# Relation sums kept per tile pair in a graph kernel, in place of a table of node-by-relation products

## The diff under test

The table of products is gone from the sorted-edges path (it stays on the general one). For each pair, DVE forms outer products of (source row) x (destination one-hot times logit), and PE multiplies them by the one-hot of the relation type, in f32: the result is, for each relation, feature and destination of the window, a sum over the pair's edges. Once per chunk, 16 f32 matmuls over the 90 relations apply the relation matrices. The indirect DMAs (still 14 per chunk) now fetch rows of 17 from a table of node features with the source logit; the destination logits of each window are broadcast by 13 small DMAs per chunk. The source one-hots have 2 classes in place of 4, so a tile takes 6 gather matmuls of 221 columns in place of 12 of about 102. All 28 pieces of the edge attributes are now reduced ahead of the norm (before: 16 there, 12 during the table).

```diff
-KC = 4
+KC = 2
...
+FILLS = ((6, 8), (8, 10), (10, 12), (12, 13), (0, 2), (2, 4), (4, 6))
+FILL_BANK = (3, 4, 5, 6, 3, 4, 5)
+OUT_BANK = 7
...
-            load_attr(range(0, RING))
-            for k, q in enumerate(W_PARTS):
-                sp.dma_start(w_stack[k * F:(k + 1) * F, :].rearrange("i (r w) -> i r w", w=YW)[:, :, 0:F],
-                             wp_tab.rearrange("(s r i) o -> s i r o", s=3, i=F)[q]).then_inc(s_w_in, 16)
-            load_attr(range(RING, ATTR_SPLIT + RING))
+            load_attr(range(0, ATTR_N))
...
+                for j in range(CW):
+                    sp.dma_start(dst_b[:, k, j, :], b_tab[bass.ds(at[j], W)].partition_broadcast(P)).then_inc(s_b3[k], 16)
...
                     pool.indirect_dma_start(
-                        mess[:, k, QT + j, F:MW], None, y_tab,
+                        x_rows[:, k, j, :], None, x2_tab,
                         bass.IndirectOffsetOnAxis(ap=di_st[:, k, j:j + 1], axis=0),
                     ).then_inc(s_r3[k], 16)
...
+            def copy_types(n, k):
...
+                act.copy(type_f[:, k, :, :], type_bf).then_inc(s_typec, 1)
+
+            def copy_fill(n, k, i):
...
+                act.copy(by_type[:, k, :, a:b, :], PS[FILL_BANK[i]][0:RELS, 0:(b - a) * W * F].rearrange(
+                    "r (w d i) -> r i w d", w=b - a, i=F)).then_inc(s_mc, 1)
...
+                    v.tensor_tensor(picked[:, w % 2], g4, m4.broadcast_to([P, G, FX, HC]), ALU.mult).then_inc(s_mask, 1)
...
+                    step(("x", w), v.tensor_reduce(x_src[:, w], picked[:, w % 2], AX.X, ALU.add))
...
+                    return v.tensor_tensor(
+                        outer[q][:, k, ws].rearrange("p w (d i) -> p w d i", i=F),
+                        got[:, :, q:q + 1, 0:F].broadcast_to([P, m, b - a, F]),
+                        loc_w[:, ws, q, a:b].rearrange("p w (d a) -> p w d a", a=1).broadcast_to([P, m, b - a, F]), ALU.mult)
...
+            def fill(n, k, i):
...
+                for j in range(a, b):
+                    for q, (d0, d1) in enumerate(PAIR_SPANS):
+                        at = (j - a) * W * F
+                        last = mm(PS[FILL_BANK[i]][0:RELS, at + d0 * F:at + d1 * F], type_f[:, k, G * j + q, :],
+                                  outer[q][:, k, j, :], start=(q == 0), stop=(q == G - 1), skip_group_check=True)
+                last.then_inc(s_m, 1)
+
+            def sum_chunk(n, k):
...
+                for i in range(F):
+                    h = 2 * F * (i % 4)
+                    last = mm(PS[OUT_BANK][h:h + 2 * F, 0:CW * W], w_out[:, i, :], by_type[:, k, i].rearrange("r w d -> r (w d)"),
+                              start=(i < 4), stop=(i >= F - 4), skip_group_check=True)
+                last.then_inc(s_scat, 1)
+
+            def gather_and_sum(n, k, here=True, ahead=True, filled=True, summed=True):
+
+                for w in range(PAIRS):
+                    if here:
+                        gather_window(n, k, PAIRS + w)
+                    if w == 0 and summed:
+                        sum_chunk(n - 2, k)
+                    if filled:
+                        fill(n - 1, 1 - k, w)
+                if filled:
+                    fill(n - 1, 1 - k, PAIRS)
+                for w in range(PAIRS):
+                    if ahead:
+                        gather_window(n + 1, 1 - k, w)
+                    if filled:
+                        fill(n - 1, 1 - k, PAIRS + 1 + w)
```

More of the change, by code:

```diff
@@ L51 @@
 QT, DT = QW * G, (CW - QW) * G
-KC = 4
+KC = 2
 HC = -(-NC // KC)
+NCP = KC * HC
+LOW = (KC * P).bit_length() - 1
 DSTS = NODES + W - 1
+PAIR_SPANS = ((0, 8), (2, 12))
+MCOLS = tuple(F * (b - a) for a, b in PAIR_SPANS)
+FILLS = ((6, 8), (8, 10), (10, 12), (12, 13), (0, 2), (2, 4), (4, 6))
+NF = len(FILLS)
+FILL_BANK = (3, 4, 5, 6, 3, 4, 5)
+FILL_BEFORE = (4, 5, 6, 3, 0, 1, 2)
+OUT_BANK = 7
 GA = 4
@@ L281, in build_gnn @@
[L281 to L284, removed]
+        cursor[0] = at_fast
+        sums = carve([P, DSTS])
+        x2_parts = carve([P, KC * 3 * FX * HC], BF16).rearrange("p (k s f h) -> p k s f h", k=KC, s=3, f=FX)
+        spread_dig = carve([P, 2 * QT * P], FP16).rearrange("p (k e) -> p k e", k=2)
@@ new lines, in build_gnn @@
+        mscale = carve([P, CW * G]).rearrange("p (w q) -> p w q", q=G)
+        factor = carve([P, CW * G * W]).rearrange("p (w q d) -> p w q d", q=G, d=W)
+        loc_w = carve([P, CW * G * W]).rearrange("p (w q d) -> p w q d", q=G, d=W)
+        type_bf = carve([P, CW * G * RELS], BF16).rearrange("p (t r) -> p t r", r=RELS)
+        type_f = carve([P, 2 * CW * G * RELS]).rearrange("p (k t r) -> p k t r", k=2, r=RELS)
+        outer = [carve([P, 2 * CW * n]).rearrange("p (k w n) -> p k w n", k=2, n=n) for n in MCOLS]
@@ L366, in build_gnn @@
         s_g = sem("window_gathered")
-        s_gc = sem("window_picked")
         s_w3 = sem("window_step")
-        s_sc = sem("message_scale")
-        s_r3 = [sem(f"y_rows_landed{k}") for k in range(2)]
-        s_msg = sem("messages_ready")
+        s_outer = sem("outer_products_ready")
+        s_r3 = [sem(f"x_rows_landed{k}") for k in range(2)]
+        s_b3 = [sem(f"dst_logits_landed{k}") for k in range(2)]
+        s_m = sem("sums_by_type")
+        s_mc = sem("sums_by_type_copied")
         s_scat = sem("chunk_summed")
+        s_ab = sem("node_logits_ready")
+        s_x2t = sem("x2_table_written")
+        s_bt = sem("dst_logit_table_written")
+        s_gen = sem("general_path_value")
         s_c3 = sem("sums_copied")
@@ L434, in _ @@
             sp.dma_start(xN[0:NODES - top, NC - 1, :], x[top:NODES, :]).then_inc(s_xc, 16)
[L436 to L446, removed]
+            sp.wait_ge(s_dig, 1)
+            sp.dma_start(rem_tab.rearrange("(b t e) -> t b e", t=P, e=P),
+                         low_digit.rearrange("p (b e) -> p b e", e=P)).then_inc(s_dig_out, 16)
+            sp.wait_ge(s_w32, 1)
+            sp.dma_start(w_tab.rearrange("(i r) o -> r i o", r=RELS), w_rel.rearrange("r (i o) -> r i o", i=F)).then_inc(s_t_out, 16)
+            sp.wait_ge(s_t_out, 16)
             def load_attr(pieces):
@@ L486, in spread_digits @@
                     sp.wait_ge(s_ohT, n - 1)
[L487 to L490, removed]
+                sp.dma_start(spread_dig[:, k, :], rem_tab[bass.ds(n * (CW * G * P), QT * P)].partition_broadcast(P)
+                             ).then_inc(s_bc[k], 16)
@@ new lines, in spread_dst_logits @@
+            def spread_dst_logits(n, k):
+                if not isinstance(n, int) or n >= 2:
+                    sp.wait_ge(s_outer, 2 * (n - 1))
+                _, at = nc.values_load_multi_w_load_instructions(
+                    first[0:1, bass.ds(n, 1), 0:CW].rearrange("a n w -> a (n w)"),
+                    engines=(mybir.EngineType.SP,), min_val=0, max_val=NODES - 1,
+                    skip_runtime_bounds_check_because="the flag is up only for node numbers")
+                for j in range(CW):
+                    sp.dma_start(dst_b[:, k, j, :], b_tab[bass.ds(at[j], W)].partition_broadcast(P)).then_inc(s_b3[k], 16)
@@ L492, in _, with chunk_inputs @@
+            def chunk_inputs(n, k):
+                spread_digits(n, k)
+                spread_dst_logits(n, k)
             with sp.If(even > 0):
                 spread_digits(0, 0)
[L494 to L501, removed]
@@ new lines, in _ @@
+                sp.wait_ge(s_bt, 16)
+                spread_dst_logits(0, 0)
+                spread_dst_logits(1, 1)
+                with sp.Fori(2, WCHUNKS - 1, 2) as n:
+                    chunk_inputs(n, 0)
+                    chunk_inputs(n + 1, 1)
+                chunk_inputs(WCHUNKS - 1, 0)
+            with sp.Else():
+                sp.wait_ge(s_split_t, 4)
+                for q in range(3):
+                    sp.dma_start(wp_tab.rearrange("(s r i) o -> s r i o", s=3, i=F)[q],
+                                 t_parts[:, q, :].rearrange("r (i o) -> r i o", i=F)).then_inc(s_t_out, 16)
+                sp.wait_ge(s_t_out, 16 * 4)
+                for k, q in enumerate(W_PARTS):
+                    sp.dma_start(w_stack[k * F:(k + 1) * F, :].rearrange("i (r w) -> i r w", w=YW)[:, :, 0:F],
+                                 wp_tab.rearrange("(s r i) o -> s i r o", s=3, i=F)[q]).then_inc(s_w_in, 16)
+                yv = y_tab.rearrange("(c p r) w -> c p (r w)", p=P, r=RELS)
+                for c in range(NC):
+                    sp.wait_ge(s_ya, c + 1)
+                    sp.wait_ge(s_yv, c + 1)
+                    sp.dma_start(yv[c], y_sb[:, c % 3, :]).then_inc(s_y_out[c % 3], 16)
@@ L583, in _ @@
             with pool.Else():
+                for k in range(3):
+                    pool.wait_ge(s_y_out[k], 16 * len(range(k, NC, 3)))
                 gathers(2, y_tab, YW)
@@ L780, in copy_sums @@
                     skip_runtime_bounds_check_because="the flag is up only for node numbers")
-                act.wait_ge(s_scat, n + 1)
-                for j in range(CW):
```

(196 more changed lines are left out.)

476 lines of the change are left out of this document (180 added, 296 removed).

## The program it belongs to

```python
W_rel = jnp.matmul(w_comp, V).reshape(num_rels, in_dim, out_dim)
h_src = h[src]
e = jnp.concatenate([h_src @ Ws.T, he @ Ws.T, h[dst] @ Ws.T], axis=1) @ Wa.T
msg = jnp.einsum('ei,eio->eo', h_src, W_rel[rel_type]) * e
h_out = jax.ops.segment_sum(msg, dst, num_segments=n_nodes)
...
x = _layernorm(x + h_out)
```

## The kernel as it stood

| stretch of the span (us) | PE busy | DVE busy | ACT busy | POOL busy | granted TensorE clock | DMA share |
|---|---|---|---|---|---|---|
| 260 to 400 (140) | 83.90 | 89.74 | 41.41 | 10.60 | 0.65 | 0.71 |
| 500 to 600 (100) | 87.85 | 94.48 | 39.22 | 74.68 | 0.86 | 0.23 |
| 800 to 900 (100) | 82.20 | 97.73 | 44.51 | 74.06 | 0.95 | 0.26 |
| 960 to 973 (13) | 1.27 | 6.45 | 0.23 | 0.00 | 0.50 | 0.14 |

### Profiler output for the unedited kernel

One profiled execution on the slowest core, in us unless ns is written; L12 is line 12 of the kernel. 1 busy time (PEld: TensorE's weight loads), 2 busy tenths in 40 slices (PEclk: granted clock), 3 DMA queues, 4 the chain that ended last, 5 costly groups with the idle time before them and its releaser, 6 DMA issues.

```text
span 973.0 us, 25106 instructions
## 1 busy us (share of the span) xinstructions
PE 722.3 (74%) x9051; PEld 564.4 (58%) x9051; DVE 841.9 (87%) x1504; ACT 412.4 (42%) x1340; POOL 424.6 (44%) x440
## 2 busy tenths in 40 slices
PE   2457677667882546897898897897988897897962
PEld 2344444444331113786787786786877786786852
DVE  4798999998356955999998989999999989999993
ACT  1365666665331324244343434444344434344331
POOL 1000000000000000777776777776777776777770
PEclk9999999999895555899897889899797889899795
DMA  4100000000962869222132122222222222222010
GB/s 87 26 1 2 1 1 1 1 1 1 44 133 83 325 250 357 48 70 45 39 66 44 39 46 64 40 49 61 39 64 47 39 53 56 39 59 52 7 8 11
DMA packets 56869, 58.34 MB, mean 60 GB/s; under 512 B 32432, under 2 KB 42334, under 8 KB 56820
## 3 DMA queue, kind: packets, MB, share of 16 engines
q1 hardware_dynamic: 40652, 53.39, 20.4%
q0 software_dynamic: 13888, 3.81, 5.9%
q10 hardware_dynamic: 2280, 0.52, 0.3%
HBM read 37.30 MB, written 20.38 MB: 59 GB/s over the span
## 4 chain that ended last, share of the span: by engine, by line
DVE 43%; PE 21%; issue 15%; DMA 9%; POOL 5%; ACT 2%; SPq 2%; ACTq 1%; DVEq 1%; POOLq 0%
DVE arena L1311 8%; DVE window L975 8%; PE ps L1585 6%; DVE arena L1297 5%; POOL arena L571 5%; DMA y_tab<-arena 5%; PE ps L1423 4%; PE ps L1592 4%; DVE arena L1292 4%; DVE window L981 3%; DVE arena L1256 3%; DVE arena L1304 3%; DMA window<-in_edge_attr 3%; PE ps L1604 3%; PE ps L1452 2%
## 5 line engine op out<-in xcount | busy, mean ns | idle before, releaser
L571 POOL DMA_INDIRECT arena<-y_tab,arena x434 | 419.2, 966 | 502.6 <-ACT arena L755 360.5
L1585 PE MATMUL ps<-arena 128*128 128x102 bf16 (+1 forms) x4464 | 287.9, 225 | 80.1 <-DVE arena L1292 65.2
L1585 PEld LDWEIGHTS ps<-arena 128*128 128x128 bf16 x4464 | 259.9, 103 | 94.6 <-DVE arena L1292 73.5
L786 ACT ACTIVATE arena<-ps,arena 32x1 f32 x403 | 101.8, 252 | 279.2 <-PE ps L1604 219.6
L1592 PE MATMUL ps<-arena 90*128 90x256 bf16 x1116 | 172.3, 296 | 2.7
L1311 DVE TENSOR_REDUCE arena<-arena 128x64 f32<-128x1024 f32 x93 | 174.0, 1871 | 0.0
L1423 PE MATMUL ps<-window 128*128 128x300 bf16 (+2 forms) x812 | 118.5, 291 | 61.3 <-DVE window L981 61.2
L674 ACT CAST arena<-ps 128x500 f32 x203 | 121.5, 598 | 79.4 <-PE ps L1426 59.8
L975 DVE TENSOR_TENSOR window<-iota_hi,doubled 128x800 bf16<-128x800 f16 (+1 forms) x232 | 131.9, 632 | 0.3 <-PE ps L1426 0.3
L1304 DVE TENSOR_TENSOR arena<-ps,arena 128x512 f32<-128x512 f32 x186 | 126.6, 681 | 0.0
L1592 PEld LDWEIGHTS ps<-arena 90*128 90x128 bf16 x1116 | 108.0, 105 | 22.8 <-DVE arena L1304 7.1
(11 more groups left out here) (201 smaller groups left out, 473.7 us busy)
## 6 DMA issues: line engine op xcount, KB each, us to landing
y_tab<-arena SPq DMA_DIRECT2D x25, 765.0 KB, 4.6
arena<-rem_tab SPq DMA_DIRECT2D x31, 384.0 KB
arena<-type_tab SPq DMA_DIRECT2D x31, 384.0 KB
arena<-y_tab,arena POOLq DMA_INDIRECT x434
window<-in_edge_attr SPq DMA_DIRECT2D x24, 256.0 KB
arena<-in_dst SPq DMA_DIRECT2D x1, 384.0 KB
arena<-in_src SPq DMA_DIRECT2D x1, 384.0 KB
arena<-in_edge_type SPq DMA_DIRECT2D x1, 384.0 KB
```

Source lines behind the costliest of these rows:

```text
L571: pool.indirect_dma_start(mess[:, k, QT + j, F:MW], None, y_tab, bass.IndirectOffsetOnAxis(ap=di_st[:, k, j:j + 1], axis=0),).then_inc(s_r ...
L1585: mm(PS[b][:, q * HC * FX:(q * HC + h) * FX], src_oh[:, k, c, t * P:(t + 1) * P], x2_parts[:, 0:h, c, s, :], start=(i == 0), stop=(i == le ...
```

## Expected

The prediction took PE (17.7 us per chunk) and POOL (17.9) to hold the loop near 18 us per chunk. Sum: 975 - 65 (ahead of the loop) + 15 (drain) + about 5 (loop) = 930 us, range 890 to 970.

## Measured

New time over old: 1.1332, so slower.

The changed kernel takes 1105.44 us (median of 4 runs, 1101.81 to 1115.19) against 976.61 us for the kernel before in the same runs: a ratio of 1.1332, 95% interval 1.1229 to 1.1435. The profiled execution has a span of 1100.0 us, 127.0 us more than the 973.0 us before.

The account below looks back on a forecast made before the run.

Parts of the forecast that it names:

- the loop's time: Chunk loop: stays near 18 us per chunk, now held by PE and POOL; about 5 us for the loop in the sum.
- the deeper pipeline: End of the kernel, after the loop: lengthens the drain by about 15 us.
- POOL's load: Chunk loop: still 14 fetches per chunk at 1.28 us apiece, 17.9 us if that cadence is POOL's own.
- The type sums in f32: PE in the chunk loop: f32 products at 1.7 ns per column, 6.3 us per chunk.
- The gain ahead of the loop: Between norm and chunk loop: 76.5 us go without the product table, some come back; gain about 65 us.
- the write of the feature table: Ahead of the loop: about 5 us come back for this write and the logits together.
- DVE's saving: DVE in the chunk loop: work lost less work gained, net about 3 us per chunk lighter.
- The 16 products over the relations: PE in the chunk loop: f32 products for the weights, up to 4.2 us per chunk.
- The old loop: Chunk loop before the change: about 17.8 us per chunk, with DVE busy over 94%.
- The outer products: DVE in the chunk loop: 3,744 elements at 1.04 ns per element, 4.5 us per chunk.
- The rival it named: PE in the loop: f32 products at clock 0.86, 20.5 us per chunk, time about 1,010 us; slower given 0.08.

## Afterwards

### Why the prediction was wrong

The prediction was 930 us (890 to 970) and faster with 0.86; the kernel got 13% slower.

**The main cause.** The changed loop hangs on POOL's 434 indexed fetches of source rows. From first to last fetch POOL took 561.3 us before and 718.8 us after, 157.5 us more: 91.2 us more waiting for other engines and 62.4 us in longer calls, with 3.9 us in gaps put down to no engine. DVE in turn waited 164.1 us for fetched rows in the loop, where it had waited 1.7 us. With the 14 fetches of each chunk made one plain DMA, which leaves out the gather by source number, and all new arithmetic kept, the kernel takes 925.98 us, 179 us less.

**The wait.** The step that failed first is the loop's time. The prediction took it as the largest of the engines' loads, near 18 us per chunk, and had the deeper pipeline cost only about 15 us at the end. It did not follow the dependence from one fetch batch to the next, and the loop took 23.3 us per chunk. The row numbers of a chunk are copied by ACT behind all evictions of the pass before, these wait for PE's fills, the fills for DVE, and DVE for the rows of an earlier fetch: a closed cycle of 47.9 us for two chunks. Copying the row numbers after the first eviction takes POOL's wait for ACT from 96.5 to 2.4 us and the time to 1037.42 us. Shortening another link of the same cycle does as much: with one broadcast of destination logits per chunk in place of 13, which leaves out their choice by window, the fetched rows on the chain of waits land 2.2 to 2.5 us after the last issue began in place of 7 to 11, and the kernel takes 1032.61 us. With both it takes 1020.62 us and not the 965 that the two gains would add up to, as then POOL runs almost without pause and is the bound.

**The longer calls.** The second step that failed is POOL's load. The prediction read POOL's cadence, 17.9 us per chunk, as a floor of the loop and carried it over unchanged, because 14 fetches stay 14 fetches. But the outer products are DVE operations with both inputs in SBUF, 4.4 us of them per chunk where the old product and mask took one input from PSUM, and a fetch call that meets one lasts up to 2.10 us in place of 0.94. With the row numbers copied early and one broadcast, the calls average 1.148 us over the execution (0.966 before the change) and POOL needs 20.6 us per chunk. With the outer products' second input replaced in that kernel by a constant, which leaves out their weights, the calls average 1.000 us and the time falls from 1020.62 to 956.68 us. The Trainium skill, "SBUF — State Buffer", section "Who interferes with whom", states that a VectorE instruction with two SBUF inputs contends with a GpSimd instruction that reads SBUF; the trace agrees, 2.10 us against 0.94. The same section of the Trainium skill also infers that such an instruction leaves the making of DMA descriptors alone; for these indexed fetches the measurement decides otherwise.

**What held, and what was mis-sized.** The type sums in f32 cost 0.98 us per two pairs, 6.4 us per chunk, against 6.3 forecast. The gain ahead of the loop was forecast as 65 us; the first fetch begins 60.4 us earlier. Its last piece is the write of the feature table, 10.4 us from issue to landing, which the prediction had at under 5 us. DVE's saving was forecast at about 3 us per chunk; in the loop it is 1.8 (17.5 us busy per chunk before, 15.7 after). The 16 products over the relations, put at up to 4.2 us per chunk, cost 1.27. The old loop was read as 17.8 us per chunk; POOL's 31 batches took 561.3 us, 18.1 each. The outer products cost 4.5 us per chunk, as forecast, though the row named for their 1.04 ns per element, 686 ns for 512 elements, gives 1.34. None of these alone comes near the 175 us by which the forecast missed.

**The old loop.** POOL paused for little in it, but DVE was busy for 17.5 of its 18.2 us per chunk and waited for no rows to speak of. Whether POOL's cadence or DVE's load held the loop before is therefore not shown.

**The rival it named.** The strongest way to the other side was to be PE, 20.5 us per chunk at a granted clock of 0.86. That is not what happened: in the loop PE was busy for 16.1 of 23.3 us per chunk, against 15.7 of 18.2 before, at a granted clock of 0.89 in both. Without the indexed fetches the loop ran at 17.2 us per chunk, there at a granted clock of 1.00; what PE would allow at 0.86 without them no run shows. The prediction gave slower a chance of 0.08, and for a reason that was not the cause.

**The end.** After the last fetch the kernel needs 55.4 us in place of 25.5. Of the 29.9 us more, 7.9 are the 25 products with the folding matrix, 10.73 us in the chain of waits where the transposes took 2.87; the rest is the drain of the deeper pipeline, forecast at 15 us and about 22.

With the early copy and the one broadcast in place, the rest of the account is: 60 us gained ahead of the loop, some 74 us lost to POOL's cadence (634.8 us from first to last fetch against 561.3), 28 us lost at the end: 42 us, as the spans show (1015.0 against 973.0).

### What to carry to other kernels

When an engine that only issues transfers runs without a pause, its cadence is the loop's floor: ask what the change does to that cadence, and which operations of other engines it will now run beside, before adding up the loads of the arithmetic engines. In a software pipeline follow the operands of the next prefetch back through the in-order queues; if the copy that releases it stands behind evictions that depend on the last prefetch, the loads add up instead of overlapping. Count small transfers beside a prefetch by what they do to its landing, and not by their bytes alone.

### What was not expected of the hardware

- A fetch call of POOL, 0.94 us alone, lasts up to 2.10 us when DVE runs an operation of 768 elements or more with both inputs in SBUF; a call that such an operation meets only at its end stays at 0.94, and the operations of 144 and 168 elements with two inputs left calls at 0.94 to 1.1. A DVE operation of the same shape and length as the 1120-element product (1.31 us) but with one input leaves the call at 0.94.
- 13 broadcasts of 48 bytes to each of 128 partitions, in place of one of 624, delay the landing of fetched rows on the chain of waits from 2.4 us to between 6.9 and 11.3, while the DMA engines are busy for 14% of the stretch; how much of it comes from the 12 more issues on SP is not told apart. The Trainium skill, "DMA: Bandwidth & Descriptors", section "Queues, rings and completion order", says that each DMA engine takes turns between the queues that have work, a packet's descriptors at a time; no run here shows the turns themselves.
- The 16 f32 products over the relations, in four groups of 32 output columns, took 1.27 us for 32 passes of 156 columns; one after another at the 0.85 ns per column of the type sums (0.98 us for 1152 columns) they would need 4.2 us, so the groups overlap.
